# Second layer's first head placed from SBUF, its bias spread a block earlier, queries four ahead, and the router one operation a step

### What does this kernel compute?

```python
# second layer (two sequences of 1024 in the inputs; the kernel holds one, S = 1024)
rk, rv = embK[idx], embV[idx]          # idx = clip(j - i, -64, 64) + 64
logits = einsum('bhqd,bhkd->bhqk', q, k) + einsum('bhqd,qkd->bhqk', q, rk)
w = softmax(logits, axis=-1)
out = einsum('bhqk,bhkd->bhqd', w, v) + einsum('bhqk,qkd->bhqd', w, rv)
y = silu(h @ w1 + fc1_bias) @ w2 + fc2_bias
return residual + 0.5 * y              # the gate of this layer

# last layer, router of 8 experts, 2 taken
scores = softmax(x @ gate_w.T, axis=-1)
topk_w, topk_i = top_k(scores, 2)
topk_w = topk_w / (topk_w.sum(-1, keepdims=True) + 1e-20) * 2.5
```

### What was edited?

1. Head 0's query and its two key stacks are copied from the split parts in SBUF, in three copies each, instead of from DRAM; the stores to DRAM stay, for the other heads. The two loads of head 0's skewed bias are issued by ScalarE among its first bias copies.
2. Head 0's bias is spread, and head 1's bias stored, in the projection block.
3. Six query buffers instead of five, each query loaded four heads ahead instead of three.
4. The feed-forward net starts at step 0: two products that stood ahead of the loop are now in its steps, and the others move by up to one step.
5. The router does one VectorE operation a step, in steps 4 to 23, with the same operations in the same order.

```diff
-    NQS, NKS, NB, NR = 5, 4, 3, 3
+    NQS, NKS, NB, NR = 6, 4, 3, 3
...
+    def place_query(self, sp, parts, n):
+        rows = self.q[0][n * PART_ROWS:(n + 1) * PART_ROWS, :]
+        sp.dma_start(rows, parts[0:DH, n:n + 1, :].broadcast_to([DH, NPART, S])).then_inc(self.q_loaded[0], 16)
+
+    def place_keys(self, sp, parts, last):
+        k = self.k_last[0] if last else self.k_first[0]
+        for y in range(NPART):
+            sp.dma_start(k[y * PART_ROWS:(y + 1) * PART_ROWS, :], parts[0:DH, :, :]).then_inc(self.k_loaded[0], 16)
...
             if n < 2:
                 act.wait_ge(self.side_freed, n + 1)
                 self.store_first_bias(act, n)
-        act.wait_ge(self.first_stored, 16)
-        self.load_first_skewed(act, 0)
+            else:
+                act.wait_ge(self.first_stored if n == 2 else self.bias_stored[0], 16)
+                self.load_first_skewed(act, n - 2)
...
-        ffn_steps = {-1: ["up 0 0", "up 0 1"], 0: ["up 0 2"], 1: ["up 0 3"], 2: ["up 1 0"], 3: ["up 1 1"],
-                     4: ["up 1 2"], 5: ["up 1 3"], 6: ["down 0 0"], 7: ["down 0 1", "down 0 2"], 8: ["down 0 3"],
-                     9: ["down 1 0"], 10: ["down 1 1"], 11: ["down 1 2"], 12: ["down 1 3"]}
+        ffn_steps = {0: ["up 0 0"], 1: ["up 0 1"], 2: ["up 0 2"], 3: ["up 0 3"], 4: ["up 1 0"], 5: ["up 1 1"],
+                     6: ["up 1 2", "up 1 3"], 7: ["down 0 0"], 8: ["down 0 1", "down 0 2"], 9: ["down 0 3"],
+                     10: ["down 1 0", "down 1 1"], 11: ["down 1 2"], 12: ["down 1 3"]}
...
-            early.store_bias(sp, 1)
             keys(1)
             query(2)
             skew_bias(1)
...
-                if head == 0:
-                    query(4)
-                elif head > 1 and head + 3 < HB:
-                    query(head + 3)
+                if head + 4 < HB:
+                    query(head + 4)
...
+            fill_bias(0, 0)
             for j in range(NW):
                 nc.gpsimd.memset(windows[j][:, 0, 0:EDGE], NOWHERE).then_inc(edges_cleared, 1)
                 nc.gpsimd.memset(windows[j][:, UT - 1, BAND - EDGE:BAND], NOWHERE).then_inc(edges_cleared, 1)
-            spread_bias(0)
-            fill_bias(0, 0)
             fill_bias(0, 1)
-            spread_bias(1)
+            early.spread_bias(pool, 1)
             fill_bias(1, 0)
...
                 early.helper_steps(pool)
+                early.spread_bias(pool, 0)
+                pool.wait_ge(early.bias_spread, 2)
...
-                split.store_steps(sp, drams, range(1))
-                sp.wait_ge(split.stored, 16 * NPART)
-                early.load_query(sp, 0)
-                split.store_steps(sp, drams, range(1, 2))
+                for n in range(NPART):
+                    split.part_ready(sp, 0, n)
+                    early.place_query(sp, parts[0], n)
+                    split.store_part(sp, drams, 0, n)
+                split.part_ready(sp, 1, 0)
+                split.store_part(sp, drams, 1, 0)
+                sp.wait_ge(split.stored, 16 * (NPART + 1))
                 early.load_query(sp, 1)
-                split.store_steps(sp, drams, range(2, 3))
+                sp.wait_ge(early.helpers_made, 2)
+                for side in (1, 2):
+                    for n in range(2 - side, NPART):
+                        split.part_ready(sp, side, n)
+                        if n == NPART - 1:
+                            early.place_keys(sp, parts[side], side == 2)
+                        split.store_part(sp, drams, side, n)
+                sp.wait_ge(early.side_freed, 2 * early.FIRST)
+                early.store_bias(sp, 1)
                 sp.wait_ge(split.stored, split.store_count())
-                sp.wait_ge(early.helpers_made, 2)
-                early.load_keys(sp, 0)
...
-                if n == 4:
-                    ex.route_peak(dve)
-                if n == 6:
-                    ex.route_share(dve)
-                if n == 8:
-                    ex.route_compare(dve)
-                if n == 10:
-                    ex.route_rank(dve)
-                if n == 12:
-                    ex.route_weigh(dve)
-                if n == 14:
-                    ex.route_split(dve)
+                ex.route_step(dve, n - 3)
```

More of the change, by code:

```diff
@@ L220, in store_steps, with part_ready, store_part @@
                 sp.dma_start(dst, self.half(n)[1][part]).then_inc(self.stored, 16)
+    def part_ready(self, sp, side, part):
+        sp.wait_ge((self.kept, self.middle_made, self.low_made)[part], side + 1 if part else self.halves[side][2])
+    def store_part(self, sp, drams, side, part):
+        d = drams[side]
+        sp.dma_start(d[:, part, :, :] if len(d.shape) == 4 else d[:, part, :], self.half(side)[1][part]).then_inc(self.stored, 16)
     def store_count(self):
@@ L291, in __init__ @@
         self.none = c.sb(ctx, f"{tag}_none", [P, UT], F32)
+        self.first_bias = c.sb(ctx, f"{tag}_first_bias", [P, UT], F32)
         self.mv = c.sb(ctx, f"{tag}_ffn_mv", [P, NT, 2], F32)
@@ L299, in __init__ @@
         self.first_stored = c.sem(ctx, f"{tag}_first_stored")
+        self.bias_spread = c.sem(ctx, f"{tag}_bias_spread")
         self.side_made = c.sem(ctx, f"{tag}_side_made")
@@ L304, in __init__ @@
         self.ffn_var = c.sem(ctx, f"{tag}_ffn_var")
-        self.ffn_root = c.sem(ctx, f"{tag}_ffn_root")
         self.ffn_normed = c.sem(ctx, f"{tag}_ffn_normed")
@@ L312, in load_query, with query_count, key_count @@
         sp.dma_start(self.q[j][0:STACK, :], query_stack(self.q_dram, head)).then_inc(self.q_loaded[j], 16)
+    def place_query(self, sp, parts, n):
[5 more added lines that the diff above has]
+            sp.dma_start(k[y * PART_ROWS:(y + 1) * PART_ROWS, :], parts[0:DH, :, :]).then_inc(self.k_loaded[0], 16)
+    def query_count(self, head):
+        return 16 * (head // self.NQS + 1) + (0 if head % self.NQS else 16 * (NPART - 1))
+    def key_count(self, head):
+        return 32 * (head // self.NKS + 1) + (0 if head % self.NKS else 32 * (NPART - 1))
     def load_keys(self, sp, head):
@@ L347, in first_products @@
             if x == 0:
-                pe.wait_ge(self.q_loaded[head], 16)
+                pe.wait_ge(self.q_loaded[head], self.query_count(head))
             after(pe, self.side_freed, n)
@@ L358, in first_keeps, with spread_bias @@
                 self.store_first_bias(act, n)
-        act.wait_ge(self.first_stored, 16)
-        self.load_first_skewed(act, 0)
+            else:
+                act.wait_ge(self.first_stored if n == 2 else self.bias_stored[0], 16)
+                self.load_first_skewed(act, n - 2)
+    def spread_bias(self, pool, head):
+        nc, rows = self.nc, self.bias_rows[head % self.NR]
+        if head == 0:
+            pool.wait_ge(self.first_stored, 16)
+        pool.wait_ge(self.bias_stored[head % 2], 16 * (head // 2 + 1))
+        after(pool, self.bias_spread, 2 * head)
+        nc.gpsimd.tensor_copy(self.first_bias[:, :], rows[:, :, 0]).then_inc(self.bias_spread, 1)
+        pool.wait_ge(self.bias_spread, 2 * head + 1)
+        nc.gpsimd.tensor_tensor(rows[:, :, :], self.below[:, :].rearrange("p (z x) -> p z x", z=1).broadcast_to([P, UT, P]),
+                                self.first_bias[:, :].rearrange("p (u z) -> p u z", z=1).broadcast_to([P, UT, P]), ALU.mult)\
+            .then_inc(self.bias_spread, 1)
     def normalise(self, dve):
         nc = self.nc
-        dve.wait_ge(self.ffn_root, 1)
+        dve.wait_ge(self.ffn_var, 2)
         nc.vector.reciprocal(self.rstd[:, :], self.rstd[:, :]).then_inc(self.ffn_var, 1)
-        dve.wait_ge(self.ffn_var, 2)
+        dve.wait_ge(self.ffn_var, 3)
         for t in range(NT):
@@ L468, in attention_band_phase @@
         bias_loaded = [early.bias_loaded] + [[c.sem(ctx, f"{tag}_bias_loaded{j}_{h}") for h in range(2)] for j in range(1, NB)]
-        bias_spread = c.sem(ctx, f"{tag}_bias_spread")
+        bias_spread = early.bias_spread
         bias_filled = c.sem(ctx, f"{tag}_bias_filled")
@@ L621, in values @@
                                       .rearrange("p m (t d) -> p m t d", t=UT)).then_inc(v_ready, 1)
[L623 to L633, removed]
             def fill_bias(head, half):
@@ L684, in _ @@
                 if head + 2 < HB:
-                    spread_bias(head + 2)
+                    early.spread_bias(pool, head + 2)
                 if head < HB:
@@ L697, in scores @@
                 if u == 0:
-                    pe.wait_ge(k_loaded[jk], 16 * 2 * (head // NKS + 1))
+                    pe.wait_ge(k_loaded[jk], early.key_count(head))
                 after(pe, window_made, n - 1)
@@ L779, in bias_rows_of @@
                 if x == 0:
-                    pe.wait_ge(q_loaded[head % NQS], 16 * (head // NQS + 1))
+                    pe.wait_ge(q_loaded[head % NQS], early.query_count(head))
                 early.bias_products(pe, head, x)
@@ L821, in ffn_work @@
                     ffn_contract(int(g), int(m))
-            for work in ffn_steps[-1]:
```

(90 more changed lines are left out.)

2 lines of the change are left out of this document (removed).

### What does the profiler show before the change?

How to read it: one execution, slowest core, us unless ns; L and a number is a source line. 1 busy time by engine, 2 the same in 40 slices (tenths; PEclk the granted TensorE clock), 3 DMA queues, 4 the chain that set the end, 5 groups by cost and what they waited for, 6 DMA issues and landing times. The chain is left out here.

```text
span 851.4 us, 18235 instructions; the slowest of 8 cores (835.4 to 851.4 us)
## 1 busy us (share of the span) xinstructions
PE 753.5 (89%) x6665; PEld 436.2 (51%) x6665; DVE 612.8 (72%) x1064; ACT 566.7 (67%) x1128; POOL 293.3 (34%) x469
## 2 busy tenths in 40 slices
PE   4699999999997468999999989899839959999997
PEld 2363333333334235555655555565526747777776
DVE  3578888888834848988886878698045756998883
ACT  5648778778785435888886878788734554545551
POOL 1550000000000534455454544444102137677720
PEclk9899999999999659999997989899968988999999
DMA  2211444553300174776776675863101032212100
GB/s 70 91 51 41 142 116 111 177 166 113 95 15 1 57 222 123 221 198 173 196 196 187 172 160 152 196 165 84 41 0 35 13 96 69 55 50 55 52 16 7
DMA packets 118866, 88.96 MB, mean 104 GB/s; under 512 B 22449, under 2 KB 106393, under 8 KB 118777
## 3 DMA queue, kind: packets, MB, share of 16 engines
q1 hardware_dynamic: 112521, 84.93, 36.2%
q10 hardware_dynamic: 6256, 2.87, 1.4%
HBM read 56.18 MB, written 31.23 MB: 103 GB/s over the span
## 5 line engine op out<-in xcount | busy, mean ns | idle before, releaser
L1393 DVE TENSOR_REDUCE l_att_negmax<-psum 128x1 f32<-128x1024 f32 x128 | 156.6, 1224 | 46.3 <-PE psum L1301 46.0
L1449 ACT ACTIVATE l_att_probsT<-psum 128x512 f32<-128x512 f32 x256 | 148.8, 598 | 39.7 <-PE psum L1323 38.0
L858 DVE TENSOR_REDUCE l_att_negmax<-psum 128x1 f32<-128x1024 f32 x128 | 156.7, 1224 | 4.4
L903 ACT ACTIVATE l_att_probsT<-psum 128x512 f32<-128x512 f32 x156 | 94.3, 608 | 16.1 <-PE psum L732 15.7
L1323 PE MATMUL psum<-l_att_qb,l_att_kb 75*128 75x512 bf16 x256 | 97.5, 384 | 0.5 <-ACT l_att_probsT L1449 0.3
L856 DVE TENSOR_TENSOR psum<-psum,l_att_bias 128x256 f32<-128x256 f32 (+1 forms) x128 | 52.5, 410 | 53.1 <-PE psum L708 47.0
L1339 PE MATMUL psum<-l_att_probsT,l_att_v 128*32 128x256 f32 x1024 | 81.6, 391 | 0.3 <-issue 0.2
L2665 ACT ACTIVATE l_probs<-psum,l_negmax 128x1024 f32<-128x1024 f32 x32 | 35.7, 1115 | 62.8 <-DVE l_negmax L2525 62.8
L1301 PE MATMUL psum<-l_att_ka,l_att_qa 72*128 72x512 bf16 x256 | 76.6, 380 | 0.6 <-ACT l_h L1126 0.6
L915 ACT ACTIVATE l_att_windows<-psum,l_att_negmax 128x256 f32<-128x256 f32 (+1 forms) x128 | 60.3, 471 | 7.9 <-DVE l_att_negmax L858 7.7
L723 PE MATMUL psum<-ident,l_att_windows 128*128 128x128 f32 x256 | 59.7, 295 | 4.1 <-ACT l_att_probsT L903 2.2
(11 more groups left out here) (416 smaller groups left out, 1630.7 us busy)
## 6 DMA issues: line engine op xcount, KB each, us to landing
l_att_bias<-l_bias_scratch SPq DMA_DIRECT2D x30, 512.0 KB, 6.5
l_band_scratch<-l_att_windows SPq DMA_DIRECT2D x128, 80.0 KB, 3.8
l_att_band<-l_band_scratch SPq DMA_DIRECT2D x16, 512.0 KB, 4.3
l_bias_scratch<-l_att_bias_rows SPq DMA_DIRECT2D x15, 512.0 KB, 6.7
l_bias_scratch<-l_fill SPq DMA_DIRECT2D x8, 384.0 KB
l_band_scratch<-l_fill SPq DMA_DIRECT2D x8, 384.0 KB
l_att_qa<-l_q_dram SPq DMA_DIRECT2D x16, 144.0 KB
l_att_ka<-l_k_dram SPq DMA_DIRECT2D x16, 144.0 KB
```

Source lines behind the costliest of these rows:

```text
L858: nc.vector.tensor_reduce(negmax[head % 2][:, u:u + 1], flat, AX.X, ALU.max, negate=True).then_inc(maxed, 1)
L903: nc.scalar.activation(probsT[n % NP][:, half * CH:(half + 1) * CH], turned_bank[half], ACT.Exp).then_inc(probs_ready[half], 1)
L1393: nc.vector.tensor_reduce(negmax[j][:, u:u + 1], score_bank[s % 2].rearrange("p a n -> p (a n)"), AX.X, ALU.max, negate=True).then_inc(max ...
L1449: nc.scalar.activation(probsT[s % NP][:, h * CH:(h + 1) * CH], turned_bank[h], ACT.Exp).then_inc(probs_ready[h], 1)
```

### How long did it take before?

| what | us |
|---|---|
| time, median of 3 runs (lowest to highest) | 859.02 (844.98 to 897.36) |
| the profiled execution's own time | 853.07 |
| its span on the slowest core (core 5) | 851.4 |
| spans of the 8 cores | 835.4 to 851.4 |
| PE (TensorE) busy | 753.5 (89%) |
| DVE (VectorE) busy | 612.8 (72%) |
| ACT (ScalarE) busy | 566.7 (67%) |
| POOL (GpSimd) busy | 293.3 (34%) |

### What was predicted before the run?

It took the second layer's start to wait on DRAM round trips, the loop on TensorE, the last attention on VectorE's router bursts. 6.5, 2.5 and 2.5 sum to 11.5 us off 853.07: 842 us, range 829 to 856.

### What happened to the run time?

Faster: a run takes 0.9% less time than it did.

| what | before | after |
|---|---|---|
| time, median of 12 runs each, us | 848.98 | 839.29 |
| ratio | | 0.991, 95% interval 0.9885 to 0.9936 |
| the profiled execution's own time, us | 853.07 | 836.53 |
| its span on the slowest core, us | 851.4 (core 5) | 834.8 (core 3) |

The kernel is faster by 0.9%, about 7.6 us (0.009 x 848.98). The ratio leaves out, on both sides, executions in which cores ran slower at a lower granted clock; the medians of all twelve hold them, and so lie 9.7 us apart. On the ratio's footing before took about 847 us (839.29 / 0.991, an estimate), 6 us less than the 853.07 of the one profiled execution. In that execution cores 4 and 5 were granted a clock of 0.946 and 0.938, where each core of after had 0.953 to 0.959, so the two spans alone overstate the gain.

A forecast was written before the change was run, and what follows sets the result against it.

The forecast's parts named there:

- start: Second layer's start: first VectorE window near 307 us, 8 us earlier; 6.5 us net of the moved products.
- loop: Second layer's loop: queries loaded four ahead remove six TensorE waits, 7.5 us on the profiled core, partly absorbed; counted 2.5 us.
- last attention: Router bursts on VectorE leave TensorE idle 4.27 us in 727 to 774; one operation a step gains 2.5 us.
- The failed step: Block before the second layer's loop: key copies land about 305, before its end at 306.4; first window near 307.
- The way to the other side: Second layer's loop, held by TensorE and DMA: earlier start lost in bias and query waits; about 858 us; slower 0.05.
- The moved feed-forward products: Two products of about 1 us each move from the idle gap into filled steps, giving back 1 to 2 us.

### Why was the prediction right in its time and wrong in its largest term?

The forecast was 842 us and a difference within 2%; measured were 839.29 us and a ratio of 0.991. It was the sum of three terms, 11.5 us, taken off 853.07. Measured are 7.6 us, off about 847 us (839.29 / 0.991, an estimate; the median of twelve executions is 848.98). So the gain was put 4 us too high and the base 6 us too high as well, and that the two errors cancel to within 3 us is luck. By the stretches of the two profiles the three terms, start, loop and last attention, are 0.8, 0.3 and 4.5 us where 6.5, 2.5 and 2.5 were forecast, with 0.4 more in the first eight tiles.

**The main cause is the router's spreading, and it was put too small.** Predicted were 2.5 us, from 4.27 us in which TensorE idles while VectorE works off groups of router operations. The router's operations spread one a step, put alone into the kernel of before, take it to 0.9927 (0.9895 to 0.996); the changes to the second layer alone give 0.9969 (0.9943 to 0.9994). The last attention shrinks from 115.8 to 111.3 us, and TensorE is busy for all of 47 us where it was busy for 42.73.

What makes the groups dear is not their work. All 19 operations take 9.9 to 11.3 us a core in groups and 3.1 to 3.2 us when spread, on the same data. In before's groups five a core last 0.6 to 2.0 us, and each of these ends within 0.15 us of the end of a GpSimd operation. Before, core 5, where the addition of 746.66 to 748.52 (1.86 us) ended against this:

```profile
746.43 1.95 POOL L2164 TENSOR_TENSOR l_v<-l_v_rows,w_fold 128x1024 f32<-128x1024 f32 x1
```

After, core 3, the same addition:

```profile
744.16 2.47 POOL L2199 TENSOR_TENSOR l_spun<-l_unit_rows,l_spin 128x514 f32<-128x514 f32 x2 [1.30 <-ACT l_unit_rows L2685]
744.18 0.24 DVE L2871 TENSOR_TENSOR l_above<-l_above,l_ties 128x128 f32<-128x128 f32 x1
```

The first row is two operations of GpSimd; the addition starts right with the first and takes 0.24 us. GpSimd's operation pays a little in turn: 1.42 us, where the same operation takes 1.28 to 1.31 us beside a router operation of 0.12 us or beside none. In all cores of after each router operation either starts 0.02 to 0.09 us behind the start of a GpSimd operation or in the last quarter of a microsecond of one, so none waits long; the one exception, on four cores, is the first reduction. In a group the first mostly gets through in the same way and a later one is caught. Not every overlap costs: with the groups one step later one comparison starts 0.2 us behind a GpSimd operation that runs 1.1 us past it, and takes 0.27 us, close behind another router operation. The kinds agree too: additions, products, scalings and casts are the ones that stretch, while reductions and reciprocals take 0.12 to 0.29 us even with a GpSimd operation running past them by 1.6 us. The Trainium skill, "SBUF — State Buffer", section "SBUF: two separate sides", says that VectorE, with two SBUF inputs or in its two-port mode, and GpSimd lock a shared pair of ports for a whole instruction, and that the other then blocks fully. By that rule, the trace agrees: 1.86 us against 0.24. Keeping the groups and moving each one step later did not free them: 10.7 us of router time, a ratio of 1.0109 (0.9993 to 1.0224) and a last attention of 120.7 us, since other GpSimd operations stand there. So the collision is shown by the traces of three placements; how much of the 4.5 us is the collision and how much is a group's mere length, or its step, is open.

**The failed step: "three copies with no read back should land before the block ends, about 305. The first window then starts near 307: 8 us earlier."** It came 0.8 us earlier. The forecast took the block's end as given, and the change moves it: the block takes 30.6 us for 24.2. In before the block ended with ScalarE's work, done 0.4 to 1.1 us ahead of its table load behind the end; now ScalarE is done 7.1 to 8.4 us ahead, and the end waits for the last store of the key parts. Six copies of keys and a wait of 3.5 us now stand ahead of that store in SyncE's queue, so it is issued 7.5 us later (307.22 for 299.7; with the key copies taken out again the store was issued 5.3 us earlier, so they are the larger part), and it lands in 6.2 us for 4.1, beside the copies and the skewed reads and stores that were moved in as well. The idle time in front of the first window was turned into idle time ahead of the block's end. Two undoings moved it in part: with head 0's keys read from DRAM again the block took 28.6 us, its last store issued early but landing in 8 us; with 1 MB of bias traffic taken out it took 29.6 us, the store landing in 4.45 us. With the copies issued by ScalarE it took 28.6, and ScalarE's issuing (8.5 us for six) became the end. So queue order and bytes both hold the end, and no single undoing brings the 24.2 us back; a combination wasn't tried.

**The way to the other side** was an earlier start that lands in waits for later transfers, about 858 us. The start did not come earlier by more than 0.8 us, so the change itself didn't test it. With 1 MB of traffic moved out of the block to the start of the loop the first window came 1.5 us earlier, TensorE waited 2.3 us for a query behind it, and the first eight tiles took 21.65 us for 17.0; that kernel took 837.61 us, a ratio of 0.9922 (0.9894 to 0.995). Whether the wait came from the earlier start or from the moved megabyte is not shown. With the key copies issued by ScalarE the first window came as much earlier with no bytes moved into the loop, and the eight tiles took 17.6 us at the median.

**The loop** was put at 2.5 us. The waits for queries went as forecast: from 325 to 580 us, 1.3 to 7.5 us a core before, none with queries four heads ahead; the forecast was read from the core with the longest. The stretch of tiles 8 to 127 went from 245.8 to 245.5 us in the two profiles; over four kernels of each kind it is 243.0 with four ahead (median of 32 cores) and 245.5 with three, and 243.0 against 244.8 among the cores whose granted clock stays at 1.00 there. With three ahead put back, the time was 838.45 us, a ratio of 0.9936 (0.9898 to 0.9975), not told apart from 0.991. In the changed kernel TensorE waits more for bands read back from DRAM (0.9 to 3.7 us on five cores, for 0.3 to 1.9 on three before). About 2 us are likely, and not shown by a time.

**The moved feed-forward products** were put at 1 to 2 us of cost. None is to be seen, but no run takes them apart from the rest of the start. The first eight tiles take 17.0 us for 17.4. In the three kernels with the old start (before, the router's spreading alone, the groups one step later) 13 of 24 cores have a further stretch of granted clock 0.50 from about 330 us on and take 19.2 to 19.5 us for these tiles, and the other 11 take 16.8 to 17.5; of the 24 cores of the changed kernel, of the second layer's changes alone and of queries three ahead, 5 have one, from about 324 us on, and take 20.3 to 23.0, and the other 19 take 16.1 to 17.8.

### What carries over to other kernels?

When a change takes a wait away behind a barrier, redo the barrier's own sum with the change in it: which transfer ends it, what now stands ahead of that transfer in its queue, and what bytes move beside it. When small VectorE operations on SBUF show times many times their usual, look for the GpSimd operation that ends with them; the price of a group holds that time and not only the sum of its usual durations, and a new place for it has to be looked up in the trace and not assumed free. Take the base of a forecast from several runs at a like granted clock, since here the one profiled execution lay 6 us above it.

### What did the runs show of the hardware that was not expected?

Spreading 19 small operations over 20 steps cut their own time from about 11 to 3.2 us, with no change in what they read or write.

Issuing was not cheap here: three copies of 48 KB each took SyncE 2.2 to 2.9 us and ScalarE 3.3 to 5.2 us to issue.

GpSimd and VectorE can each hold up the other: an addition of 0.24 us took 1.86 us inside a GpSimd operation, and a GpSimd operation that the addition started beside took 1.42 us for 1.28 to 1.31.

TensorE's granted clock can fall again inside the loop's first tiles behind idle time. The kernel with the second layer's changes alone, on core 1 (tiles 0 to 8 in 22.7 us) and on core 0 (16.9 us):

```profile
315.00:320.00 5.00, 4.89 (x15) 2.02 (x14) 4.20 (x6) 2.64 (x5) 3.79 (x10) 0.78 0.40 101
320.00:325.00 5.00, 2.65 (x10) 1.16 (x9) 3.74 (x5) 1.78 (x4) 0.00 (x0) 0.90 0.88 250
325.00:330.00 5.00, 4.59 (x12) 1.57 (x11) 1.66 (x2) 1.54 (x3) 4.79 (x3) 0.50 0.26 73
```

```profile
317.00:322.00 5.00, 4.29 (x18) 1.45 (x16) 4.90 (x7) 3.51 (x8) 0.80 (x1) 1.00 0.68 197
322.00:330.00 8.00, 6.21 (x37) 3.90 (x38) 5.17 (x8) 6.73 (x13) 4.89 (x4) 1.00 0.47 132
```

After 2.65 us of work in 5 the clock is at 0.50, the 1.2 GHz level, for the next 5 us; where TensorE was busy for 4.29 of 5 it stayed at 1.00, the 2.4 GHz level. The difference over eight tiles is 5.8 us, the wait for a query (2.2 us for 0.2) and the slower clock together.
